# Two full-array matmuls more in each quad of a causal attention kernel

## The chip, the core and the metric

The kernel runs on one core of a Trainium2 chip. Its engines are TensorE (PE, its weight loads shown apart as PEld), VectorE (DVE), ScalarE (ACT), GpSimd (POOL) and SyncE (SP, which issues the DMAs). They run side by side and wait for one another by semaphores. The metric is the device time of one execution in microseconds, the median of several runs. TensorE's clock is granted at one of two levels, 1.2 and 2.4 GHz; the profile writes them as 0.50 and 1.00, and a stretch that has both shows a value in between.

## What is computed

Four layers on a batch of 8 sequences of 512 tokens with 128 features: a Hopfield-like attention, an attention with mixture of experts, a state-space layer, and the attention with experts once more. The change lies in the causal attention of the second and fourth layer, 16 heads of 8 features:

```python
scores = jnp.einsum('bhqd,bhkd->bhqk', q, k) / jnp.sqrt(jnp.float32(HD))
causal = jnp.tril(jnp.ones((s, s), dtype=bool))
scores = jnp.where(causal, scores, -jnp.inf)
attn = jax.nn.softmax(scores, axis=-1)
y = jnp.einsum('bhqk,bhkd->bhqd', attn, v)
```

## The kernel before

`attention` is called twice, for layer 2 and layer 4. It works in quads: four heads of one sequence, so 4 quads a sequence (a batch, `b`) and 32 quads a call. For the softmax, each row's largest score must be known first. TensorE computes scores with queries on the partitions (`maximum`, L967) into one of two PSUM banks `m0` and `m1`, and VectorE takes their largest and writes it to `top`. A quad has 12 such maxima, n = 0 to 11, listed in `TOPS`: n = 0 to 3 hold two heads each and get their mask by one more matmul (L971, a 128x128 identity as weights); n = 4 to 7 have 384 keys and n = 8 to 11 have 512, and there VectorE masks while it reads (L1075). The two banks take turns: TensorE may write maximum n once VectorE has read n - 2 (the wait on `m_read`). After n = 11 the tops are transposed on TensorE (`turn`, L979, it needs all twelve), copied by VectorE (L1086) and shifted by DMA into a row of the queries `qs`, so that the second pass of scores has them subtracted.

That second pass (`scores`, L995) has keys on the partitions and goes to `s`; ScalarE takes the exponential (L945), GpSimd clears what the mask forbids (L930), and TensorE multiplies with the values (`product`, L1009, one for each of four key blocks). VectorE divides by the sums (L1092, L1096, L1101), and in the last quad of each batch it transposes the result once more (`to_features`, L1108, between n = 9 and n = 10).

The order on TensorE is written out by hand in `quad`: for key block kb it issues the scores of block kb + 1 and the first two maxima of kb's three between them, then the product of kb, then the third maximum. So n = 2, 5, 8 and 11 each stand right behind a product. The maxima belong to the quad two ahead (`LEAD`). Two quads' maxima are computed ahead of the loop, which then runs 32 quads a call, the last two without maxima. TensorE works through its queue strictly in that order.

Of the kernel before, what the change touches and what calls it, by code (L numbers as in the profile page):

```python
# [398 lines left out]
def hopfield(nc, name, v, q_stack, k_stack, wt, spread, state_parts, parts):  # L399
# [6 lines left out]
    with Scope(nc, name) as sc:  # L406
# [21 lines left out]
        TOPS = [(j, qt) for j in range(4) for qt in range(NT)]  # L428
        TURN = len(TOPS)

        def fixed(c):
            return isinstance(c, int)
# [5 lines left out]
        def pairs(c):  # L438

            return [(k, kb) for kb in range(NT) for k in kinds(c)]  # L440
# [32 lines left out]
        def has_tops(c, g, back=0):  # L473

            return not fixed(c) or LAG <= QUADS * c + g + LEAD - back < LAG + NQ

        def tops(c, g):

            return (c - 2, g + LEAD) if g + LEAD < QUADS else (c - 1, g + LEAD - QUADS)

        def use(q, n):
            return (TURN + 1) * (QUADS * q[0] + q[1]) + n

# [12 lines left out]
        with nc.Block() as block:  # L496

            @block.sync
            def _(sp):
# [23 lines left out]
                def shift(b, g):  # L523

                    sp.wait_ge(m_read, use((b, g), TURN) + 1)
                    sp.wait_ge(set_up, 2 * RING)
# [85 lines left out]
            def _(pe):  # L612
# [12 lines left out]
                def turn(c, g):  # L625

                    q = tops(c, g - 1) if g else (c - 2, 1)
                    pe.wait_ge(m_read, use(q, TURN))
                    pe.transpose(m_ps[(g + 1) % 2][0:4 * NT, 0:P],
# [33 lines left out]
                def slot(c, g):  # L663
                    n = len(pairs(c))
                    each = TURN // n
                    taken = range(each) if has_tops(c, g) else ()
# [23 lines left out]
            def _(dve):  # L690
# [11 lines left out]
                def turned(c, g):  # L702

                    q = tops(c, g - 1) if g else (c - 2, 1)
                    dve.wait_ge(m_done, use(q, TURN) + 1)
                    if not fixed(c) or QUADS * c + g - LAG + 1 >= 2:
# [86 lines left out]
def attention(nc, name, v, q_stack, k_stack, wt, spread, parts):  # L793
# [5 lines left out]
    with Scope(nc, name) as sc:  # L799
        qs = [sc.sb(f"qs{i}", [P, 2, S], BF16) for i in range(RING)]  # L800
# [7 lines left out]
        identb, future = sc.sb("identb", [P, P], BF16), sc.sb("future", [P, P], BF16)  # L808
# [16 lines left out]

        TOPS = [((par, par + 2), qt) for qt in range(2) for par in range(2)] + [((j,), qt) for qt in range(2, NT) for j in range(4)]
        TURN = len(TOPS)
        M_AHEAD = 2
        AHEAD = RING

# [12 lines left out]
        def use(i, n):  # L843

            return (TURN + 1) * i + n
# [11 lines left out]
        with nc.Block() as block:  # L857

            @block.sync
            def _(sp):  # L860
# [16 lines left out]
                def shift(b, g):  # L877

                    i, r = b * QUADS + g, g % RING
                    sp.wait_ge(m_read, M_AHEAD + use(i, TURN) + 1)  # L880
                    sp.wait_ge(set_up, RING)
# [69 lines left out]
            def _(pe):  # L951
                pe.sem_inc(scored, NU * AHEAD)
                pe.sem_inc(weighed, NT * AHEAD)
                pe.sem_inc(m_done, M_AHEAD)

                def maximum(b, g, n):

                    i, r, (heads, qt) = b * QUADS + g, g % RING, TOPS[n]
                    keys = (qt + 1) * P
                    if n == 0:  # L960
                        pe.wait_ge(ld[r], LOADS * 16 * (b + 1))
                    pe.wait_ge(m_read, M_AHEAD + use(i, n) - 2 + 1)
                    m = m_ps[use(g, n) % 2]
                    pair = len(heads) == 2
                    for k, j in enumerate(heads):
                        at, to = slice(TILE * (j % 2), TILE * (j % 2 + 1)), k * keys
                        mm = pe.matmul(m[:, to:to + keys], qs[r][at, j // 2, qt * P:(qt + 1) * P],  # L967
                                       ks[r][at, j // 2, 0:keys], start=(k == 0), stop=not pair, skip_group_check=True)
                    if pair:
                        diagonals = m[:, 0:2 * keys].rearrange("p (k c) -> p k c", c=keys)[:, :, qt * P:keys]  # L970
                        mm = pe.matmul(diagonals, identb[:, :], future[:, :].unsqueeze(1).to_broadcast([P, 2, P]),  # L971
                                       start=False, stop=True, skip_group_check=True)
                    mm.then_inc(m_done, 1)

                def turn(b, g):

                    i = b * QUADS + g
                    pe.wait_ge(m_read, M_AHEAD + use(i, TURN))
                    pe.transpose(m_ps[use(g, TURN) % 2][0:4 * NT, 0:P],  # L979
# [33 lines left out]
                def quad(b, g, ahead):  # L1013

                    last = not ahead and g + 1 == QUADS
                    each = TURN // NT
                    for kb in range(NT):
                        tops = range(kb * each, (kb + 1) * each) if ahead else ()
                        soon = [u for u in range(NU) if UNITS[u][0] == (kb + 1) % NT]
                        if kb + 1 == NT and last:  # L1020
                            soon = []
                        for k in range(2):
                            for u in soon[k:k + 1]:
                                if kb + 1 < NT:
                                    scores(b, g, u)
                                else:
                                    scores(*later(b, g, 1), u)
                            if kb == 0 and k == 0 and (ahead or g + LEAD == QUADS):
                                turn(*later(b, g, LEAD - 1))
                            for m in tops[k:k + 1]:  # L1030
                                maximum(*later(b, g, LEAD), m)
                        product(b, g, kb)
                        for m in tops[2:]:
                            maximum(*later(b, g, LEAD), m)
# [6 lines left out]
                for g in range(LEAD):  # L1041
                    if g:
                        turn(0, g - 1)
                    for n in range(TURN):
                        maximum(0, g, n)
# [5 lines left out]
            def _(dve):  # L1051
                NM.lead(dve)
                FM.lead(dve)
                dve.sem_inc(m_read, M_AHEAD)
                for r in range(RING):
# [9 lines left out]
                def maximum(b, g, n):  # L1065
                    i, (heads, qt) = b * QUADS + g, TOPS[n]
                    keys = (qt + 1) * P
                    dve.wait_ge(m_done, M_AHEAD + use(i, n) + 1)
                    m = m_ps[use(g, n) % 2]
# [1387 lines left out]
def program(nc, x_dram, pack_a, pack_f, pack_s, out):  # L2457
# [4 lines left out]
    with Scope(nc, "all") as sc:  # L2462
# [5 lines left out]
        def causal(name, spread, parts, way_out=None):  # L2468
            causal_prepare(nc, name, x, h, v, wt, stacks[0], stacks[1], parts, way_out)
            attention(nc, name + "_attn", v, stacks[0], stacks[1], wt, spread, parts)  # L2470
            out_and_experts_prepare(nc, name, x, h, spread, rows, planes, logits, wt)
# [101 lines left out]
```

## Time and profile before

| | |
|---|---|
| median of 3 runs | 2910.28 us (2906.55 to 2910.72) |
| the profiled execution | 2913.81 us, span 2912.1 us |
| mean granted clock over the span | 0.808 |
| busy: TensorE, VectorE, ScalarE, GpSimd | 69%, 71%, 44%, 28% |
| causal attention, layer 2 | about 882 to 1240 us of the span |
| causal attention, layer 4 | about 2336 to 2696 us of the span |

The profile has one row for each instruction or group of like instructions: the line of the kernel, the engine, the tile written and the tiles read, shapes, and in brackets how long the engine sat idle before it and which instruction released it. A view by stretches gives the busy time of each engine in each stretch and the granted clock (PEclk). Matmuls are pipelined and their ends are modelled, so what a matmul costs its queue is read from where the next one starts.

### The profile page before, as it was taken

How to read it: one execution, taken by the hardware profiler on the slowest of the kernel's cores; microseconds unless marked ns; L12 is line 12 of the kernel's file. 1: busy time of each engine (PE TensorE's matmuls, PEld its weight loads, DVE VectorE, ACT ScalarE, POOL GpSimd, SP SyncE). 2: the span in 40 equal slices, each digit the busy share in tenths (PEclk: the TensorE clock that was granted, in tenths of full speed). 3: DMA queues.
4: the chain of work that ended last, by engine and by line, in shares of the span. 5: the costliest groups of instructions: out<-in, count | busy, mean ns of one | idle time of the engine just before them, and what ended most of it. 6: DMA issues, size and time to landing. Idle time of an engine off the chain costs nothing. (4 is left out here: it accounts for less than half of the span.)

```text
span 2912.1 us, 44043 instructions
## 1 busy us (share of the span) xinstructions
PE 2005.7 (69%) x10732; PEld 680.4 (23%) x10732; DVE 2075.6 (71%) x4301; ACT 1270.2 (44%) x1555; POOL 802.6 (28%) x992
## 2 busy tenths in 40 slices
PE   4479999998657888762226767676676578887622
PEld 2211222211222222242111111111123222222421
DVE  6647777788577878667258889898945777876671
ACT  5778999985432545400023333333223334554000
POOL 2200000000131323210225666666611313333102
PEclk8799999999777999855657677777688779998555
DMA  4332111210141111120300000000001411110203
GB/s 150 92 91 59 55 56 56 59 38 27 54 118 49 46 46 42 34 87 0 106 0 0 1 0 0 0 0 0 0 1 41 127 44 46 46 46 30 87 0 105
DMA packets 131987, 133.56 MB, mean 46 GB/s; under 512 B 18240, under 2 KB 120768, under 8 KB 131648
## 3 DMA queue, kind: packets, MB, share of 16 engines
q1 hardware_dynamic: 130624, 129.95, 15.4%
q0 software_dynamic: 1280, 2.62, 0.3%
q8 instruction: 38, 0.62, 0.1%
q14 instruction: 45, 0.37, 0.0%
HBM read 68.80 MB, written 57.02 MB: 43 GB/s over the span
## 5 line engine op out<-in xcount | busy, mean ns | idle before, releaser
L606 ACT ACTIVATE h_pr<-h_s 128x1024 f32<-128x1024 f32 x512 | 498.0, 1022 | 97.5 <-PE h_s L645 86.1
L945 ACT ACTIVATE layer_attn_pr<-layer_attn_s 128x1024 f32<-128x1024 f32 (+2 forms) x384 | 327.6, 881 | 341.3 <-PE layer_attn_s L995 340.9
L699 DVE TENSOR_REDUCE h_top<-h_m 128x1 f32<-128x512 f32 x512 | 333.3, 680 | 105.0 <-PE h_m L622 104.1
L2333 POOL TENSOR_TENSOR all_v<-ss_st,ss_c_sb 128x512 f32<-128x512 f32 x256 | 345.2, 1351 | 213.9 <-DVE ss_st L2270 212.5
L930 POOL TENSOR_SCALAR_AFFINE_SELECT layer_attn_pr<-layer_attn_pr 128x256 f32<-128x256 f32 (+1 forms) x384 | 185.5, 483 | 502.6 <-ACT layer_attn_pr L945 502.4
L1075 DVE CUSTOM_DVE_ANT_0 layer_attn_masked_m<-layer_attn_m,layer_attn_ramp 128x384 bf16<-128x384 f32 (+1 forms) x512 | 303.4, 614 | 20.1 <-PE layer_attn_m L967 13.0
L967 PE MATMUL layer_attn_m<-layer_attn_ks,layer_attn_qs 64*128 64x128 bf16 (+3 forms) x1024 | 283.2, 321 | 49.3 <-DVE layer_attn_top L1075 37.0
L2270 DVE TENSOR_TENSOR_SCAN ss_st<-ss_decay,ss_u 128x512 f32<-128x512 f32 x256 | 309.5, 1209 | 0.0
L658 PE MATMUL h_o<-h_pr,h_vq 128*32 128x512 f32 x2048 | 274.5, 608 | 0.5 <-ACT h_pr L606 0.5
L2038 PE MATMUL ss_u<-ss_stack,ss_spread 96*128 96x512 bf16 x256 | 117.4, 471 | 177.9 <-DVE ss_st L2270 177.8
L645 PE MATMUL h_s<-h_qs,h_ks 64*128 64x512 bf16 x1024 | 223.1, 386 | 6.9 <-ACT h_pr L606 5.6
L1071 DVE TENSOR_REDUCE layer_attn_top<-layer_attn_m 128x2 f32<-128x256 f32 (+1 forms) x256 | 142.9, 559 | 103.5 <-PE layer_attn_m L971 98.2
L2262 DVE TENSOR_TENSOR ss_u<-ss_fb,ss_u 128x512 f32<-128x512 f32 x256 | 174.0, 683 | 58.4 <-PE ss_u L2038 57.0
L1009 PE MATMUL layer_attn_o<-layer_attn_pr,layer_attn_vq 128*32 128x512 f32 (+3 forms) x2048 | 202.7, 469 | 4.3 <-POOL layer_attn_pr L930 4.0
L622 PE MATMUL h_m<-h_ks,h_qs 64*128 64x512 bf16 x512 | 190.9, 383 | 18.0 <-DVE h_top L699 17.5
L995 PE MATMUL layer_attn_s<-layer_attn_qs,layer_attn_ks 64*128 64x512 bf16 (+3 forms) x1024 | 178.9, 315 | 10.6 <-ACT layer_attn_pr L945 10.4
L587 POOL COPY h_vq<-all_v 128x128 f32<-128x128 f32 (+1 forms) x64 | 18.6, 293 | 526.4 <-PE h_o L658 526.4
L967 PEld LDWEIGHTS layer_attn_m<-layer_attn_ks,layer_attn_qs 64*128 64x128 bf16 x1024 | 85.9, 95 | 300.9 <-DVE layer_attn_top L1075 167.4
L645 PEld LDWEIGHTS h_s<-h_qs,h_ks 64*128 64x128 bf16 x1024 | 52.9, 93 | 257.9 <-ACT h_pr L606 224.2
L2048 PE MATMUL ss_y_ps<-all_v,space_wt_s 128*32 128x512 f32 x512 | 103.5, 894 | 5.7 <-POOL all_v L2333 4.7
L2169 ACT ACTIVATE ss_stack<-ss_m_ps 96x512 bf16<-96x512 f32 x64 | 37.8, 590 | 142.5 <-PE ss_m_ps L2029 142.5
L2038 PEld LDWEIGHTS ss_u<-ss_stack,ss_spread 96*128 96x128 bf16 x256 | 25.7, 102 | 312.7 <-DVE ss_st L2270 261.8
(347 smaller groups left out, 3061.5 us busy)
## 6 DMA issues: line engine op xcount, KB each, us to landing
layer_attn_qs<-stack_q SPq DMA_DIRECT2D x128, 98.0 KB
h_ks<-stack_k SPq DMA_DIRECT2D x128, 96.0 KB
stack_q<-heads_layer_q_part SPq DMA_DIRECT2D x96, 128.0 KB, 2.3
stack_k<-heads_layer_k_part SPq DMA_DIRECT2D x96, 128.0 KB, 2.3
layer_attn_ks<-stack_k SPq DMA_DIRECT2D x128, 96.0 KB
expert_planes<-layer_experts_in_zeros SPq DMA_DIRECT2D x16, 512.0 KB, 2.9
h_qs<-stack_q SPq DMA_DIRECT2D x64, 98.0 KB
stack_q<-heads_h_q_part SPq DMA_DIRECT2D x48, 128.0 KB, 2.3
```

The source lines that it names most:

```text
L606: act.activation(pr[2 * (p % 2) + p2][:, :, :], s_ps[p2][:, :, :], ACT.Exp, scale=1.0)\
L622: pe.matmul(m_ps[(g + n) % 2][:, :], qs[SECOND][q[1]][at, j // 2, qt * P:(qt + 1) * P], ks[SECOND][q[1]][at, j // 2, :], start=True, stop= ...
L645: mm = pe.matmul(s_ps[p2][:, par, :], ks[k][g][at, p2, kb * P:(kb + 1) * P], qs[k][g][at, p2, :], start=True, stop=True)
L658: mm = pe.matmul(o_of(g, c, k)[32 * j:32 * j + ONES, :], vq[parity(g, c, k)][:, kb, j, :], pr[2 * (p % 2) + j // 2][:, j % 2, :], start=(k ...
L699: dve.tensor_reduce(top[g % 2][:, j % 2, j // 2, qt:qt + 1], m_ps[(g + n) % 2][:, :], AX.X, ALU.max, negate=True).then_inc(m_read, 1)
L930: pool.affine_select(out=diag, in_=diag, compare_op=ALU.is_ge, fill=0.0, base=0, pattern=pattern, channel_multiplier=-1).then_inc(masked, 1)
L945: act.activation(pr_of(g, u)[:, :, 0:w], s_ps[u % 2][:, :, 0:w], ACT.Exp, scale=SCALE)\
L967: mm = pe.matmul(m[:, to:to + keys], qs[r][at, j // 2, qt * P:(qt + 1) * P], ks[r][at, j // 2, 0:keys], start=(k == 0), stop=not pair, ski ...
L1009: mm = pe.matmul(o_ps[g % 2][32 * j:32 * j + ONES, lo:S], vq[g % 2][:, kb, j, :], p, start=(kb == 0), stop=(kb == NT - 1), skip_group_chec ...
L1075: dve.tensor_tensor_reduce(out=masked_m[n % 2][:, 0:keys], in0=m[:, 0:keys], in1=ramp[:, S - keys:S], scale=-1.0, scalar=3e38, op0=ALU.add ...
L2270: dve.tensor_tensor_scan(out=st[j % STATES][:, :], data0=decay[f][:, :], data1=u_ps[BANK[j]][:, :], initial=0.0, op0=ALU.mult, op1=ALU.add ...
L2333: pool.tensor_tensor(hc[j % HC], st[j % STATES][:, :], c_sb[f][:, :], ALU.mult)\
```

## The change

Two of a quad's twelve maxima, n = 5 and n = 8, get one matmul more ahead of their own. It uses the 128x128 identity `identb` as weights and the first 512 columns of all 128 rows of the quad's queries as moving data, in bf16, and writes the whole bank that the maximum's own matmul then overwrites. Nothing reads what it wrote. It stands behind the wait for the bank and raises no semaphore. There are 2 x 32 x 2 = 128 of them in an execution.

```diff
         TURN = len(TOPS)
+        FILLED = (5, 8)
...
                     pair = len(heads) == 2
+                    if n in FILLED:
+                        pe.matmul(m[:, :], identb[:, :], qs[r][:, 0, :], start=True, stop=True, skip_group_check=True)
                     for k, j in enumerate(heads):
```

The lines below the change move down by three (L967, L971, L979, L995 and L1009 become L970, L974, L982, L998 and L1012); L967 is then the line of the new matmul.

TensorE's queue in a quad of the loop, around n = 5. `o` is written by the products, `m` by the maxima, `s` by the scores. Before:

```order
L1009 MATMUL layer_attn_o<-layer_attn_pr,layer_attn_vq 32x384 [waits layer2_attn_masked]
L1009 MATMUL layer_attn_o<-layer_attn_pr,layer_attn_vq 32x384 x3
L962 REGISTER_ALU
L967 MATMUL layer_attn_m<-layer_attn_ks,layer_attn_qs 128x384 [waits layer2_attn_m_read]
L995 MATMUL layer_attn_s<-layer_attn_qs,layer_attn_ks 128x128 [waits layer2_attn_exped]
L995 MATMUL layer_attn_s<-layer_attn_qs,layer_attn_ks 128x128 x3
L962 REGISTER_ALU
L967 MATMUL layer_attn_m<-layer_attn_ks,layer_attn_qs 128x384 [waits layer2_attn_m_read]
L962 REGISTER_ALU
L967 MATMUL layer_attn_m<-layer_attn_ks,layer_attn_qs 128x384 [waits layer2_attn_m_read]
```

and now:

```order
L1012 MATMUL layer_attn_o<-layer_attn_pr,layer_attn_vq 32x384 [waits layer2_attn_masked]
L1012 MATMUL layer_attn_o<-layer_attn_pr,layer_attn_vq 32x384 x3
L963 REGISTER_ALU
L967 MATMUL layer_attn_m<-layer_attn_qs,layer_attn_identb 128x512 [waits layer2_attn_m_read]
L970 MATMUL layer_attn_m<-layer_attn_ks,layer_attn_qs 128x384
L998 MATMUL layer_attn_s<-layer_attn_qs,layer_attn_ks 128x128 [waits layer2_attn_exped]
L998 MATMUL layer_attn_s<-layer_attn_qs,layer_attn_ks 128x128 x3
L963 REGISTER_ALU
L970 MATMUL layer_attn_m<-layer_attn_ks,layer_attn_qs 128x384 [waits layer2_attn_m_read]
L963 REGISTER_ALU
L970 MATMUL layer_attn_m<-layer_attn_ks,layer_attn_qs 128x384 [waits layer2_attn_m_read]
```

The matmul with the identity as weights has come between the product of key block 1 and n = 5, it carries the wait for the bank, and n = 5, the scores of the last key block, and n = 6 and 7 come behind it.

The same queue further on, around n = 8. Before:

```order
L1009 MATMUL layer_attn_o<-layer_attn_pr,layer_attn_vq 32x256 [waits layer2_attn_masked]
L1009 MATMUL layer_attn_o<-layer_attn_pr,layer_attn_vq 32x256 x3
L962 REGISTER_ALU
L967 MATMUL layer_attn_m<-layer_attn_ks,layer_attn_qs 128x512 [waits layer2_attn_m_read]
L989 ISA [waits layer2_attn_loaded1]
L990 ISA [waits layer2_attn_shift1]
L995 MATMUL layer_attn_s<-layer_attn_qs,layer_attn_ks 128x512 [waits layer2_attn_exped]
L995 MATMUL layer_attn_s<-layer_attn_qs,layer_attn_ks 128x512
L962 REGISTER_ALU
L967 MATMUL layer_attn_m<-layer_attn_ks,layer_attn_qs 128x512 [waits layer2_attn_m_read]
```

and now:

```order
L1012 MATMUL layer_attn_o<-layer_attn_pr,layer_attn_vq 32x256 [waits layer2_attn_masked]
L1012 MATMUL layer_attn_o<-layer_attn_pr,layer_attn_vq 32x256 x3
L963 REGISTER_ALU
L967 MATMUL layer_attn_m<-layer_attn_qs,layer_attn_identb 128x512 [waits layer2_attn_m_read]
L970 MATMUL layer_attn_m<-layer_attn_ks,layer_attn_qs 128x512
L992 ISA [waits layer2_attn_loaded1]
L993 ISA [waits layer2_attn_shift1]
L998 MATMUL layer_attn_s<-layer_attn_qs,layer_attn_ks 128x512 [waits layer2_attn_exped]
L998 MATMUL layer_attn_s<-layer_attn_qs,layer_attn_ks 128x512
L963 REGISTER_ALU
L970 MATMUL layer_attn_m<-layer_attn_ks,layer_attn_qs 128x512 [waits layer2_attn_m_read]
```

Again the new matmul stands right behind the product, here of key block 2, and n = 8, the next quad's scores and n = 9 come after it. The other engines' instructions are as they were.

## Rows read from the trace of the kernel before

**Rows 1.** The page's head and its first part: busy time and share.

```profile
span 2912.1 us, 44043 instructions
...
PE 2005.7 (69%) x10732; PEld 680.4 (23%) x10732; DVE 2075.6 (71%) x4301; ACT 1270.2 (44%) x1555; POOL 802.6 (28%) x992
```

**Rows 2.** Stretches, both attentions: length, busy PE, PEld, DVE, ACT, POOL, clock, DMA.

```profile
882.00:1240.00 358.00, 298.89 (x2215) 92.47 (x2213) 266.28 (x781) 164.55 (x192) 103.72 (x224) 0.91 0.14 41
2336.00:2696.00 360.00, 297.23 (x2221) 93.98 (x2220) 266.22 (x781) 173.91 (x201) 104.02 (x224) 0.92 0.14 41
```

**Rows 3.** Order of time, DVE, one quad at full clock: start, duration, instruction.

```profile
961.29 1.45 DVE L1071 TENSOR_REDUCE layer_attn_top<-layer_attn_m 128x2 f32<-128x512 f32 x2 [1.11 <-PE layer_attn_m L971]
...
963.74 0.55 DVE L1075 CUSTOM_DVE_ANT_0 layer_attn_masked_m<-layer_attn_m,layer_attn_ramp 128x384 bf16<-128x384 f32 x1
...
965.04 0.55 DVE L1075 CUSTOM_DVE_ANT_0 layer_attn_masked_m<-layer_attn_m,layer_attn_ramp 128x384 bf16<-128x384 f32 x1
...
965.72 0.69 DVE L1075 CUSTOM_DVE_ANT_0 layer_attn_masked_m<-layer_attn_m,layer_attn_ramp 128x512 bf16<-128x512 f32 x1
...
971.32 0.69 DVE L1071 TENSOR_REDUCE layer_attn_top<-layer_attn_m 128x2 f32<-128x512 f32 x1 [1.11 <-PE layer_attn_m L971]
```

**Rows 4.** Order of time, PE, the same quad.

```profile
963.09 0.33 PE L967 MATMUL layer_attn_m<-layer_attn_ks,layer_attn_qs 64*128 64x384 bf16 x1
...
964.62 0.64 PE L1009 MATMUL layer_attn_o<-layer_attn_pr,layer_attn_vq 128*32 128x256 f32 x8
965.19 0.39 PE L967 MATMUL layer_attn_m<-layer_attn_ks,layer_attn_qs 64*128 64x512 bf16 x1
...
968.44 0.28 PE L979 MATMUL layer_attn_m<-all_wt,layer_attn_top 128*16 128x128 f32 x1 [0.74 <-DVE layer_attn_top L1075]
...
968.87 0.28 PE L971 MATMUL layer_attn_m<-layer_attn_future,layer_attn_identb 128*128 128x256 bf16 x1
969.08 0.34 PE L995 MATMUL layer_attn_s<-layer_attn_qs,layer_attn_ks 64*128 64x384 bf16 x2
```

**Rows 5.** Groups by shape, PE, 920 to 1039 us: busy, mean ns, idle.

```profile
L967 PE MATMUL layer_attn_m<-layer_attn_ks,layer_attn_qs 64*128 64x512 bf16 x48 | 18.5, 386 | 2.5 <-DVE layer_attn_top L1075 2.3
L967 PE MATMUL layer_attn_m<-layer_attn_ks,layer_attn_qs 64*128 64x384 bf16 x48 | 16.0, 333 | 6.2 <-DVE layer_attn_top L1075 4.1
```

**Rows 6.** Stretches, one slow quad each, from copy L1086 to the next.

```profile
903.75:918.17 14.42, 13.08 (x72) 3.35 (x71) 7.30 (x21) 5.89 (x8) 3.66 (x9) 0.56 0.11 30
...
1040.11:1054.40 14.29, 12.95 (x71) 3.39 (x69) 8.39 (x25) 5.18 (x6) 2.79 (x7) 0.55 0.12 35
...
1166.35:1180.67 14.32, 12.98 (x71) 3.39 (x69) 8.39 (x25) 5.18 (x6) 2.79 (x7) 0.55 0.11 35
2359.29:2372.46 13.17, 11.35 (x72) 3.17 (x71) 7.26 (x22) 5.85 (x8) 3.66 (x9) 0.71 0.11 32
...
2413.39:2426.54 13.15, 11.81 (x71) 3.29 (x69) 8.38 (x24) 5.18 (x6) 2.78 (x6) 0.61 0.13 41
...
2620.33:2634.69 14.36, 13.02 (x71) 3.39 (x69) 8.39 (x24) 5.18 (x6) 2.78 (x6) 0.55 0.12 34
```

**Rows 7.** Order of time, PE, in the slow quad 1040.11 to 1054.40.

```profile
1043.92 0.40 PE L971 MATMUL layer_attn_m<-layer_attn_future,layer_attn_identb 128*128 128x256 bf16 x1
1044.25 0.61 PE L995 MATMUL layer_attn_s<-layer_attn_qs,layer_attn_ks 64*128 64x256 bf16 x4
...
1047.41 0.50 PE L967 MATMUL layer_attn_m<-layer_attn_ks,layer_attn_qs 64*128 64x384 bf16 x1
...
1048.68 0.50 PE L967 MATMUL layer_attn_m<-layer_attn_ks,layer_attn_qs 64*128 64x384 bf16 x1 [0.56 <-DVE layer_attn_top L1075]
...
1050.12 0.60 PE L967 MATMUL layer_attn_m<-layer_attn_ks,layer_attn_qs 64*128 64x512 bf16 x1
```

**Rows 8.** Order of time, DVE and then PE, just ahead of that slow quad.

```profile
1037.61 0.71 DVE L1108 STREAM_TRANSPOSE layer_attn_feat<-layer_attn_tokn 128x512 f32<-128x512 f32 x1
...
1039.58 0.38 PE L979 MATMUL layer_attn_m<-all_wt,layer_attn_top 128*16 128x128 f32 x1 [1.21 <-DVE layer_attn_top L1075]
```

## The prediction

> **What bounds the kernel now.** I read the page's busy times first: VectorE is busy for 71% of the span and TensorE for 69% [rows 1], so no engine bounds the whole, and the stage has to be looked at by itself. The two attentions take 358 and 360 us at a mean clock of 0.91 and 0.92 [rows 2]: for some of that time TensorE has only 1.2 GHz. Then I read one quad at full clock in order of time. VectorE reads its first two-head maximum of 512 columns at 961.29 and the next quad's at 971.32, so a quad takes 10.03 us [rows 3]. Within it the two engines take turns. From n = 2 to n = 11 VectorE has work nearly all the time and TensorE waits for banks. Then `turn` waits for n = 11, idle 0.74 us [rows 4], and TensorE runs turn, masked pairs, scores and the first product while VectorE sits 1.11 us [rows 3]. It is one chain that passes between them: a delay of VectorE in the first part or of TensorE in the second lengthens the quad.
>
> The slow stretches come next. Beside the starts of the two calls (14.42 and 13.17 us), four quads take 14.29, 14.32, 13.15 and 14.36 us at a clock of 0.55 to 0.61 [rows 6]. Against 10.03 that is 4.26 + 4.29 + 3.12 + 4.33 = 16.0 us: what the two calls lose to falls of the clock once it has risen. All four follow the last quad of a batch, the one in which VectorE transposes the result between n = 9 and n = 10 (L1108, one of the four is shown); there `turn` has TensorE idle for 1.21 us and not 0.74 [rows 8]. There are 8 such quads in a call, 16 in all.
>
> **What one added matmul costs TensorE's queue, at full clock.** No row shows 512 columns with 128x128 weights. The nearest is the mask matmul L971, with the same weights and 256 columns: it starts at 968.87 and the scores behind it at 969.08, so 0.21 us [rows 4]. The further 256 columns are priced from the maxima: 386 ns for 512 and 333 ns for 384 columns, 53 ns for 128 [rows 5], so 0.106. Sum 0.32 us. Of L971's 0.21 its own 256 columns are 0.106; the other 0.10 is the change of weights behind it, which is thus not hidden.
>
> The Trainium skill, TensorE: Matmul & The Clock Gate, Part 2, says that the queue pulls a weight load ahead of running matmuls where the row groups don't conflict or the load goes to the background buffer. If that held here an added matmul would cost its 0.21 of columns alone, a quad below 0.25 and the forecast 2950; L971's row speaks against it.
>
> **Behind n = 5.** The added matmul pushes n = 5 from 963.09 to 963.41, and its end from 963.42 to 963.74. Where VectorE does wait for a maximum, at n = 8, it starts 0.14 us after the matmul's end (965.19 + 0.39 to 965.72) [rows 3, 4]. So VectorE could start n = 5 at 963.88; it starts now at 963.74 [rows 3]. Of 0.32 us, 0.18 lies beside the read of n = 4, and 0.14 is delay. n = 6, n = 7, and the product of key block 2 behind them inherit it, since n = 7 waits for the read of n = 5.
>
> **Behind n = 8.** Here is no cover. VectorE ends n = 7 at 965.04 + 0.55 = 965.59 and starts n = 8 at 965.72: it waits already. n = 8's matmul starts at 965.19, right behind the product that began at 964.62 [rows 3, 4]; it is TensorE's queue that holds it, not the bank. So the full 0.32 is delay. From there VectorE goes without a gap to n = 11, `turn` waits for n = 11, and all of the next quad for `turn`. The scores queued behind go to ScalarE, which is busy for 44% [rows 1], and its exponentials shift with the quad. So a quad at full clock costs 0.14 + 0.32 = **0.46 us**, 10.49 us for 10.03. Bounds: 0.25 a quad if weight changes are hidden (0.21 twice, less 0.18), 0.64 if n = 5 has no cover (0.32 twice).
>
> **At half clock.** L971 at 1043.92 to the scores at 1044.25 is 0.33; 384 and 512 columns take 0.50 and 0.60 [rows 7], so 256 more are 0.20: 0.53 for one added matmul. In a slow quad TensorE is busy for 12.95 of 14.29 us [rows 6] and idles 0.56 for VectorE ahead of n = 7 [rows 7]. I take the full 1.06 a quad; the low bound, if that idle time takes up one of them, is 0.5.
>
> **The sum with the falls as they are.** 64 quads: 4 ahead of the loops and the 2 starts run mostly at half clock, 4 are the falls, 54 are at full clock. 54 x 0.46 + 10 x 1.06 = 24.8 + 10.6 = 35.4 us. From the profiled execution, 2913.81 us, that gives 2949.2. The median of the runs is 2910.28, 3.5 below it, so 2945.7.
>
> **What the falls do.** This is the part that no row prices. For the change: it gives TensorE full-array work in each quad, in the half in which it waits for VectorE. Against it: the longest idle stretch of a quad, the one ahead of `turn`, gets nothing. Both new matmuls come before n = 9, and `turn` still waits for VectorE's n = 11, so the 0.74 and 1.21 us stay [rows 4, 8]. And the quad gets longer with the same real work. So I expect falls to stay. Their number can lie between 0 and one in each of the 16 batch-end quads, or more if other quads fall too. Now 4 of 16 fall, on which quad depends on where the fall meets the quad, and a quad of another length meets it differently; I take the middle of 0 and 16, eight. A fall costs 16.0 / 4 = 4.0 us, and 0.6 more since added matmuls cost 1.06 there and not 0.46. Four more falls: 18.4 us. 2945.7 + 18.4 = **2964 us**. With 5 to 16 falls it is 2950 to 3001; with the bounds of 0.25 and 0.64 in 54 quads, 11 us less or 10 more.
>
> **The rivals.** *The clock holds.* The full-array work keeps the clock up and no quad falls. Then 58 x 0.46 + 6 x 1.06 - 16.0 = 17.1 us, 2910.3 + 17.1 = 2927: still slower, since 0.46 in each quad is more than the falls cost now. For it: only 4 of the 60 quads of the loops that still compute maxima fall today. Against it: the idle time ahead of `turn`. With falls between 0 and 4 the time is 2927 to 2946.
>
> *Cheap matmuls and a clock that holds: faster.* If the delay of VectorE is 0.1 us a quad and not 0.46, because the weights load beside the product, n = 8 has slack that the rows of one quad don't show, or the chain takes it up elsewhere, and all falls go, the sum is 64 x 0.1 - 16.0 = -9.6, 2901 us. It decides at 16.0 / 64 = 0.25 us a quad, just my lower bound. If the starts also gain (4.39 and 3.14 us over 10.03), 2893. For it: nothing but the 0.18 us that n = 5 has. Against it: the 0.13 us that VectorE waits ahead of n = 8 already.
>
> *The clock falls far more often.* If the lengthened quad meets a fall in every second quad, 30 in all, 26 more falls are 120 us: 3065. For it: each quad keeps a stretch of idle TensorE, and the falls of today show that such a quad can lose the clock. Against it: from 1054.40 to 1166.35 no quad is slow [rows 6], which is eleven quads of 10.03 or somewhat more in a row.
>
> That the full-array matmuls don't do what such fillers can be for, hold the clock, is part of the forecast itself.
>
> **How the numbers follow.** Forecast, 5 to 16 falls: 0.45. Clock holds or falls stay as few as now: 0.22. Far more falls: 0.18. Cheap matmuls: 0.15, of which 0.11 is faster and 0.04 within 0.2%. From the second case 0.02 more is within 0.2% (at 0.25 a quad and no falls). A measurement of this kernel can tell about 0.2%, 6 us, from no change. So faster 0.11, same 0.06, slower 0.83. The range leaves out the faster end of the cheap case below 2905 and the upper half of the many falls: 2905 to 3050.
>
> **What would show it.** In the profile after: the added matmul starts right behind a product and n = 8 starts 0.32 us later; VectorE's idle time ahead of n = 8 grows from 0.13 to about 0.45 and ahead of n = 5 from nothing to 0.14; a quad at full clock takes 10.49 us; `turn` still idles 0.7 us or more; and the number of quads above 13 us in rows by quad says which rival it is. The prediction is wrong if a quad at full clock stays under 10.28 us, or if the quads above 13 us are none or more than half.

## The result, and the profile after

The changed kernel takes 2960.97 us, the median of four runs (2957.09 to 2973.48). Before took 2910.50 beside it (2906.55 to 2915.93), so the ratio is 1.018, with an interval of 1.0145 to 1.0214: slower, by 1.5 to 2.1%. Forecast were 2964 us and a range of 2905 to 3050. The time is close, but one step behind it missed, as the rows show.

The page's head and busy times of after, against [rows 1]:

```profile
span 2955.3 us, 44299 instructions
...
PE 2043.8 (69%) x10860; PEld 695.0 (24%) x10860; DVE 2086.2 (71%) x4301; ACT 1269.5 (43%) x1555; POOL 800.1 (27%) x992
```

The span is 43.2 us longer (2955.3 for 2912.1), with 128 matmuls more on TensorE. Where the 43.2 lie, stretches tell. The columns are length, busy PE, PEld, DVE, ACT, POOL, clock, DMA share, GB/s. Of before, first a batch of four quads at full clock, then what I call the loop of each call: from the third quad's copy of the turned maxima to the last, 29 quads, without the start of the call.

```profile
958.84:999.42 40.58, 34.42 (x278) 11.13 (x277) 32.67 (x97) 20.60 (x24) 12.93 (x28) 1.00 0.16 46
918.17:1221.25 303.08, 258.58 (x2003) 82.02 (x2001) 237.60 (x703) 149.43 (x174) 93.52 (x204) 0.95 0.15 43
2372.46:2675.41 302.95, 257.01 (x2003) 82.41 (x2001) 237.32 (x703) 156.96 (x181) 93.82 (x203) 0.96 0.15 43
```

The same of after, then the second quad of each call, a long slow quad and a short one (these four are stretches like those of [rows 6]):

```profile
1142.27:1184.77 42.50, 36.20 (x287) 11.91 (x285) 33.53 (x97) 20.59 (x24) 12.76 (x28) 1.00 0.15 44
917.05:1240.53 323.48, 278.29 (x2061) 88.25 (x2059) 243.28 (x703) 149.14 (x174) 92.42 (x204) 0.94 0.14 41
2392.32:2716.58 324.26, 277.27 (x2061) 88.73 (x2059) 242.40 (x703) 156.65 (x181) 92.51 (x203) 0.94 0.14 41
904.76:917.05 12.29, 10.40 (x73) 3.07 (x73) 7.27 (x21) 5.85 (x8) 3.65 (x9) 0.84 0.12 33
2377.21:2392.32 15.11, 13.77 (x74) 3.54 (x73) 7.28 (x21) 5.78 (x8) 3.54 (x8) 0.58 0.10 28
1047.42:1061.42 14.00, 12.58 (x73) 3.42 (x71) 8.34 (x25) 5.06 (x6) 2.79 (x6) 0.63 0.13 39
1003.53:1015.31 11.78, 10.28 (x73) 3.13 (x71) 8.21 (x25) 5.14 (x6) 2.79 (x7) 0.86 0.15 46
```

The loops are 20.4 and 21.3 us longer; the first two quads of the calls are 1.6 longer together, and all else is the same (2255 us in both spans). The batch gives the delay: (42.50 - 40.58) / 4 = 0.48 us a quad at full clock.

A loop's other part are its slow quads, those in which the granted clock falls to its lower level for a time. Quads at full clock differ by their place in the batch (in after 10.39, 10.61, 10.40 and 11.09 us from copy to copy), so I count a slow quad's excess over the quad of its place. In before the excesses are those of four quads, 16.5 us with some tenths beside them. After has 16 slow quads, 31.0 us together: four long ones (13.81 to 14.00 us, like the 14.00 at clock 0.63 above) and twelve short ones (11.77 to 12.52, like the 11.78 at 0.86). So the loops' 41.7 us are 14.5 from falls, and the 27.2 that remain are delay, 0.47 for each of 58 quads.

TensorE in order of time, one quad of after at full clock (columns: start, duration, instruction, idle time ahead of it), against [rows 4]:

```profile
975.78 0.39 PE L967 MATMUL layer_attn_m<-layer_attn_qs,layer_attn_identb 128*128 128x512 bf16 x1
976.10 0.33 PE L970 MATMUL layer_attn_m<-layer_attn_ks,layer_attn_qs 64*128 64x384 bf16 x1
...
977.46 0.64 PE L1012 MATMUL layer_attn_o<-layer_attn_pr,layer_attn_vq 128*32 128x256 f32 x8
978.04 0.39 PE L967 MATMUL layer_attn_m<-layer_attn_qs,layer_attn_identb 128*128 128x512 bf16 x1
978.36 0.39 PE L970 MATMUL layer_attn_m<-layer_attn_ks,layer_attn_qs 64*128 64x512 bf16 x1
...
981.61 0.28 PE L982 MATMUL layer_attn_m<-all_wt,layer_attn_top 128*16 128x128 f32 x1 [0.74 <-DVE layer_attn_top L1078]
```

Each added matmul holds the maximum behind it for 0.32 us (975.78 to 976.10, 978.04 to 978.36), and the idle time ahead of `turn` is still 0.74. VectorE in that quad, against [rows 3]:

```profile
975.98 0.52 DVE L1078 CUSTOM_DVE_ANT_0 layer_attn_masked_m<-layer_attn_m,layer_attn_ramp 128x384 bf16<-128x384 f32 x1
...
976.58 0.56 DVE L1078 CUSTOM_DVE_ANT_0 layer_attn_masked_m<-layer_attn_m,layer_attn_ramp 128x384 bf16<-128x384 f32 x1
...
978.89 0.69 DVE L1078 CUSTOM_DVE_ANT_0 layer_attn_masked_m<-layer_attn_m,layer_attn_ramp 128x512 bf16<-128x512 f32 x1 [0.24 <-PE layer_attn_m L970]
...
986.48 0.52 DVE L1078 CUSTOM_DVE_ANT_0 layer_attn_masked_m<-layer_attn_m,layer_attn_ramp 128x384 bf16<-128x384 f32 x1
```

From one n = 4 to the next it is 10.50 us (975.98 to 986.48); this is one quad, and the mean of the batch is 10.63 us for 10.15 before. Within it n = 5 starts 0.60 us behind n = 4, for 0.46 before (963.28 and 963.74). VectorE waits for n = 8 in the brackets. Over a batch of four quads the group of the 512-column maxima (n = 8 to 11, 16 instructions) shows it; before, then after (columns: count, busy, mean ns, idle ahead and its releaser):

```profile
L1075 DVE CUSTOM_DVE_ANT_0 layer_attn_masked_m<-layer_attn_m,layer_attn_ramp 128x512 bf16<-128x512 f32 x16 | 10.5, 687 | 0.4
```

```profile
L1078 DVE CUSTOM_DVE_ANT_0 layer_attn_masked_m<-layer_attn_m,layer_attn_ramp 128x512 bf16<-128x512 f32 x16 | 10.5, 688 | 1.2 <-PE layer_attn_m L970 1.2
```

The wait grew from 0.1 to 0.3 us a quad.

### The profile page after: what moved, and what is told of

It reads as the page before. It is cut to its first block and busy times, and to the rows that moved or that the text cites. A ratio compares the mean times of both kernels' runs of the same rounds, so it can differ in the third digit from the quotient of the medians.

```text
span 2955.3 us, 44299 instructions
## 1 busy us (share of the span) xinstructions
PE 2043.8 (69%) x10860; PEld 695.0 (24%) x10860; DVE 2086.2 (71%) x4301; ACT 1269.5 (43%) x1555; POOL 800.1 (27%) x992
## 5 line engine op out<-in xcount | busy, mean ns | idle before, releaser
L970 PE MATMUL layer_attn_m<-layer_attn_ks,layer_attn_qs 64*128 64x128 bf16 (+3 forms) x1024 | 275.6, 323 | 52.0 <-DVE layer_attn_top L1078 47.3
L1012 PE MATMUL layer_attn_o<-layer_attn_pr,layer_attn_vq 128*32 128x512 f32 (+3 forms) x2048 | 211.1, 486 | 4.0 <-POOL layer_attn_pr L931 3.8
L998 PE MATMUL layer_attn_s<-layer_attn_qs,layer_attn_ks 64*128 64x512 bf16 (+3 forms) x1024 | 169.1, 318 | 10.6 <-ACT layer_attn_pr L946 10.4
L970 PEld LDWEIGHTS layer_attn_m<-layer_attn_ks,layer_attn_qs 64*128 64x128 bf16 x1024 | 86.2, 96 | 259.0 <-DVE layer_attn_top L1078 124.2
```

The costliest lines, as they stand in the source:

```text
L1012: mm = pe.matmul(o_ps[g % 2][32 * j:32 * j + ONES, lo:S], vq[g % 2][:, kb, j, :], p, start=(kb == 0), stop=(kb == NT - 1), skip_group_chec ...
```

## The experiments

Open were three things: whether the delay adds up from the two places as worked out; whether the falls come from the idle time ahead of `turn`, which the change leaves alone, or from the longer quad; and whether it matters how much of the array works. Each expectation names its theory and its rival, and some tell falls by the time at the lower clock: by length and clock, the short slow quad above (11.78 us at 0.86) holds about 3.3 us of it and the long one (14.00 at 0.63) about 10.4. Added matmuls write what nothing reads, as in the change. Each group of kernels had its own runs of before: medians 2910.42, 2912.98 and 2913.14 us. The table sums up what follows. "Quad" is a batch of four at full clock over four, less 10.145 (for the quads of `stretch` alone, four single ones). Slow quads are those over 1 us above their place, within the loops; long ones are over 2.8 us above it. In stretch and turn1 one slow quad is the first of the first loop, into which the low clock of the start still runs. The change and turn2 were profiled twice, the others once.

| kernel | median us | ratio (interval) | quad, us | slow quads (long) | their excess, us |
|---|---|---|---|---|---|
| before | 2910.28 | 1 | 0 | 4 (4) | 16.5 |
| the change | 2960.97 | 1.018 (1.0145 to 1.0214) | +0.48 | 16 (4) | 31.0 |
| n5_only | 2948.21 | 1.0127 (1.0109 to 1.0144) | +0.16 | 13 (8) | 39.5 |
| n8_only | 2932.23 | 1.0077 (1.0060 to 1.0094) | +0.32 | 8 (0) | 13.1 |
| thin | 2937.93 | 1.0081 (1.0051 to 1.0111) | +0.23 | 9 (3) | 18.7 |
| turn2 | 2896.54 | 0.9953 (0.9938 to 0.9968) | 0 | 0 | 0 |
| stretch | 2959.42 | 1.0156 (1.0139 to 1.0173) | +0.23 | 16 (11) | about 46 |
| both | 2928.50 | 1.0053 (1.0036 to 1.0070) | +0.48 | 1 (0) | 1.5 |
| turn1 | 2901.40 | 0.9961 (0.9946 to 0.9976) | 0 | 4 (1) | 8.5 |
| thin_turn2 | 2905.08 | 0.9968 (0.9957 to 0.9980) | 0 | 0 | 0 |

The batches are of the first call. In the second call the four kernels with matmuls ahead of `turn` (turn2, both, turn1, thin_turn2) have one longer quad in each batch, by 0.23 to 0.54 us; turn2 below shows why.

**n5_only: the first place alone.**

```diff
-        FILLED = (5, 8)
+        FILLED = (5,)
```

> Only the added matmul ahead of n = 5 is kept. Theory (price by cover: 0.14 us a quad at n = 5, and falls of the clock that come from TensorE's idle time ahead of the turn): quads at full clock of 10.17 us, VectorE's wait ahead of n = 8 stays near 0.12 us; 64 x 0.14 = 9 us and falls for 15 to 30 us as against 16 before: 2915 to 2935. Rival (n = 5 lies in slack altogether): quads of 10.03 us and a time within 6 us of before.

The batch of four, one loop and one slow quad (columns as above):

```profile
1138.69:1179.89 41.20, 36.13 (x282) 11.57 (x281) 33.43 (x97) 20.61 (x24) 12.77 (x28) 1.00 0.15 45
920.46:1238.63 318.17, 280.83 (x2032) 86.38 (x2030) 243.07 (x703) 149.51 (x174) 92.43 (x203) 0.91 0.14 41
...
1004.60:1019.29 14.69, 13.35 (x72) 3.47 (x70) 8.39 (x24) 5.18 (x6) 2.78 (x6) 0.56 0.11 34
```

(41.20 - 40.58) / 4 = 0.16 us a quad, for 0.14 worked out ahead. VectorE's wait ahead of n = 8 was to stay near 0.12 us and is gone; in that batch:

```profile
L1078 DVE CUSTOM_DVE_ANT_0 layer_attn_masked_m<-layer_attn_m,layer_attn_ramp 128x512 bf16<-128x512 f32 x16 | 10.5, 687 | 0.0
```

VectorE's own product between n = 6 and n = 7 takes 460 ns here for 294 before (the part on the cover shows it for the change), so VectorE has a part in the 0.16. The time is above the 2915 to 2935 expected: 58 x 0.16 = 9 us of the 38 over before are delay, and falls are the larger part, 39.5 us for the 15 to 30 expected. One matmul, where VectorE was nearly covered, brought 13 slow quads. Four of them are the second quad of one fall, as here, where the clock stays at 0.50 across the copy at 1064.55:

```profile
1052.00:1068.00 16.00, 14.82 (x75) 3.59 (x72) 8.39 (x24) 5.18 (x6) 3.55 (x8) 0.50 0.10 28
```

So these are nine falls.

**n8_only: the second place alone.**

```diff
-        FILLED = (5, 8)
+        FILLED = (8,)
```

> Only the added matmul ahead of n = 8 is kept. Theory: it has no cover, so quads at full clock of 10.35 us, VectorE's wait ahead of n = 8 about 0.44 us, 64 x 0.32 = 20 us, with falls for 15 to 30 us: 2928 to 2948. Rival (the two share one stall, so that one of them alone costs nearly all of the 0.47 us): quads of 10.45 us or more, 2940 to 2960.

```profile
1043.34:1085.21 41.87, 34.67 (x283) 11.79 (x281) 32.67 (x97) 20.60 (x24) 12.92 (x28) 1.00 0.15 45
916.18:1224.06 307.88, 255.65 (x2032) 85.58 (x2030) 237.24 (x703) 149.31 (x174) 93.27 (x203) 0.98 0.15 43
...
1085.21:1096.96 11.75, 9.97 (x72) 3.02 (x70) 8.13 (x24) 5.14 (x6) 2.73 (x7) 0.85 0.15 46
```

(41.87 - 40.58) / 4 = 0.32: no cover, as worked out. VectorE's group of 512-column maxima now waits the full price, in that batch:

```profile
L1078 DVE CUSTOM_DVE_ANT_0 layer_attn_masked_m<-layer_attn_m,layer_attn_ramp 128x512 bf16<-128x512 f32 x16 | 10.5, 687 | 1.7 <-PE layer_attn_m L970 1.7
```

That is 0.43 a quad for 0.1, and 0.16 + 0.32 is the 0.48 of the change. The slow quads are twice as many as before, but all short (11.72 to 12.88 us), and cost less together, 13.1 us for the 15 to 30 expected. The profiled execution (2926.87 us) was the fastest of its four.

**thin: both places, 32 of 128 columns of the array.**

```diff
-                        pe.matmul(m[:, :], identb[:, :], qs[r][:, 0, :], start=True, stop=True, skip_group_check=True)
+                        pe.matmul(m[0:32, :], identb[:, 0:32], qs[r][:, 0, :], start=True, stop=True, skip_group_check=True)
```

> The two added matmuls stay at n = 5 and n = 8 with all 512 columns and 128 rows, but load only 32 columns of the identity as weights, so they take TensorE's queue for nearly the same time with a quarter of the array. Theory (the delay lengthens the quad; the full array's work in the change shortens a fall but does not prevent it): quads at full clock of 10.3 to 10.5 us, as many falls as with the change but mostly of 10 us and more and not 3.4, so as slow as the change or slower: 2955 to 3010. Rival (falls depend on the quad's length alone): falls as short as with the change and a time of 2945 to 2962.

```profile
1088.61:1130.11 41.50, 35.70 (x287) 11.90 (x285) 33.29 (x98) 20.60 (x24) 12.76 (x28) 1.00 0.16 45
919.66:1228.21 308.55, 266.21 (x2061) 87.15 (x2059) 241.28 (x703) 149.38 (x174) 92.57 (x204) 0.97 0.15 43
```

The quad is only 0.23 us longer, and the time, 2937.93 us (2921.18 to 2943.33), lies below both expected ranges. Rows of an added matmul ahead of n = 5 show why, of thin and then the weight load of the change:

```profile
976.38 0.85 PE L1012 MATMUL layer_attn_o<-layer_attn_pr,layer_attn_vq 128*32 128x384 f32 x8
977.05 0.38 PE L967 MATMUL layer_attn_m<-layer_attn_qs,layer_attn_identb 128*32 128x512 bf16 x1
...
976.87 0.09 PEld L967 LDWEIGHTS layer_attn_m<-layer_attn_qs,layer_attn_identb 128*32 128x32 bf16 x1 [0.34 <-DVE layer_attn_top L1074]
```

```profile
975.77 0.10 PEld L967 LDWEIGHTS layer_attn_m<-layer_attn_qs,layer_attn_identb 128*128 128x128 bf16 x1 [0.62 <-DVE layer_attn_top L1074]
```

The 32 columns of weights are loaded while the product still runs, 0.18 us ahead of their matmul, which starts 0.67 us behind the product's start. The change's 128 columns are loaded only just ahead of the matmul at 975.78, 0.79 behind the product's start (974.99). That is 0.12 us at each of two places, and 0.25 us is what the quad is shorter than the change's.

Nine slow quads take 18.7 us, 2.1 each for 1.9 in the change, and 3 of 9 are long for 4 of 16: that less of the array at work makes most falls long, fell. But the quad's length differs from the change as well as the array, and this run doesn't separate the two.

**turn2: two matmuls in the idle time ahead of `turn`, none at n = 5 and 8.**

```diff
                 def turn(b, g):
                     i = b * QUADS + g
+                    pe.wait_ge(m_read, M_AHEAD + use(i, TURN) - 1)
+                    for _ in range(2):
+                        pe.matmul(m_ps[use(g, TURN) % 2][:, :], identb[:, :], qs[g % RING][:, 0, :], start=True, stop=True, skip_group_check=True)
                     pe.wait_ge(m_read, M_AHEAD + use(i, TURN))
```

They write the bank that `turn` overwrites, once n = 10 has been read; `turn` itself waits for n = 11 as ever.

> No added matmul at n = 5 and n = 8; instead two of the same full-array matmuls ahead of the turn, into the turn's own bank once VectorE has read n = 10 from it, where TensorE idles 0.74 us before. Theory (that idle time is where the clock is lost, and it covers the matmuls): quads at full clock stay at 10.03 us, the four falls of the kernel before go or nearly all go: 2885 to 2900, faster than before. Rival (full-array matmuls do not hold the clock, or do not fit): four falls or more stay, or quads grow by 0.1 us or more: 2908 to 2925.

A batch of four and both loops:

```profile
957.16:997.74 40.58, 36.75 (x286) 11.59 (x285) 32.67 (x97) 20.60 (x24) 12.93 (x28) 1.00 0.16 46
916.51:1210.54 294.03, 266.30 (x2061) 84.07 (x2059) 236.87 (x703) 149.34 (x174) 93.60 (x204) 1.00 0.15 45
2356.57:2654.52 297.95, 265.04 (x2061) 84.03 (x2059) 236.57 (x703) 157.61 (x181) 93.91 (x203) 1.00 0.15 44
```

The batch is as long as before, 40.58, and both loops run at clock 1.00 without one slow quad. TensorE's groups by shape in that batch show why the quad pays nothing; before's `turn` in its batch, then turn2's added matmuls and `turn`:

```profile
L979 PE MATMUL layer_attn_m<-all_wt,layer_attn_top 128*16 128x128 f32 x4 | 1.1, 277 | 3.2 <-DVE layer_attn_top L1075 3.2
```

```profile
L980 PE MATMUL layer_attn_m<-layer_attn_qs,layer_attn_identb 128*128 128x512 bf16 x8 | 2.4, 384 | 0.7 <-DVE layer_attn_top L1078 0.6
...
L982 PE MATMUL layer_attn_m<-all_wt,layer_attn_top 128*16 128x128 f32 x4 | 1.1, 278 | 0.1
```

Of 3.2 us of idle time ahead of four turns 0.8 are left; the matmuls lie where TensorE waited for VectorE's last maximum. The time lies in the theory's range. The second loop gains less (5.0 us, not 9.05), since every fourth quad takes 10.45 instead of 10.01 there (ScalarE, then TensorE):

```profile
2466.13 1.28 ACT L945 ACT_TABLE_LOAD   x1 [1.74 <-PE layer_attn_s L998]
...
2468.51 0.34 PE L998 MATMUL layer_attn_s<-layer_attn_qs,layer_attn_ks 64*128 64x384 bf16 x2 [0.73 <-ACT layer_attn_pr L945]
2468.77 0.60 PE L980 MATMUL layer_attn_m<-layer_attn_qs,layer_attn_identb 128*128 128x512 bf16 x2
2469.22 0.27 PE L982 MATMUL layer_attn_m<-all_wt,layer_attn_top 128*16 128x128 f32 x1
```

In that quad ScalarE loads a table for 1.28 us, as it does once a batch in the second loop and never in the first. TensorE waits 0.73 us for ScalarE ahead of the scores, so the added matmuls come late and `turn` behind them.

**stretch: a longer quad, no matmul.** VectorE adds 352 columns into an unused tile ahead of n = 8.

```diff
+        pad = sc.sb("pad", [P, S])
...
+                    if n == 8:
+                        dve.tensor_tensor(pad[:, 0:352], ramp[:, 0:352], ramp[:, 0:352], ALU.add)
```

> No added matmul at all; VectorE adds 352 columns into a buffer that nothing reads, ahead of its n = 8, so that a quad gets 0.3 us longer as with the added matmul at n = 8 alone, without work for TensorE. Theory (a longer quad brings more falls; the full-array matmul at n = 8 shortens each to 3.4 us): quads at full clock of 10.3 to 10.4 us and six falls or more, nearly all of 10 us and more: 2935 to 2965, above the 2932 of n8_only. Rival (falls come from the added matmuls, not from the length): four falls, 2925 to 2934.

One loop, a long slow quad, and a quad at full clock:

```profile
918.47:1246.01 327.54, 277.65 (x2003) 84.62 (x2001) 249.97 (x733) 150.23 (x174) 93.24 (x203) 0.88 0.14 40
...
1015.36:1029.96 14.60, 13.26 (x71) 3.45 (x71) 8.91 (x25) 5.18 (x6) 3.19 (x8) 0.55 0.10 28
1029.96:1040.11 10.15, 8.62 (x71) 2.87 (x69) 8.39 (x26) 5.11 (x6) 3.14 (x7) 1.00 0.14 40
```

Quads at full clock take 10.15, 10.40, 10.14 and 10.84 us by place, 0.23 longer on the mean, as in thin. TensorE's work is before's, and 16 quads are slow, 11 of them long (nearly all were expected to be), about 46 us; the time is the theory's. So a quad that is longer by a quarter of a microsecond is enough to bring falls; no added matmul is needed. Its length is not separated from the idle time that TensorE gains with it. Thin has quads of the same length with two matmuls more in them, and loses 18.7 us in 9 slow quads: at one length, work for TensorE at n = 5 and n = 8 goes with fewer falls too. So turn2 doesn't show that it is the place ahead of `turn` that counts, and not only more work in a quad that gets no longer; two matmuls at another place that leave the length alone were not run.

**both: the change's diff and turn2's together.**

> The change as it is, and two of the same matmuls ahead of the turn as well. Theory (delay and clock are two separate terms): no quad loses the clock, quads at full clock stay at 10.50 us on average with 0.47 us more than before in each, so turn2's time plus 64 x 0.47 = 30 us: 2920 to 2936. Rival (the falls come with the longer quad whatever fills it): ten falls or more stay and the time is 2945 or above.

```profile
1003.51:1046.02 42.51, 37.54 (x291) 12.37 (x293) 33.53 (x98) 20.61 (x24) 12.77 (x28) 1.00 0.16 44
918.51:1227.89 309.38, 273.41 (x2090) 89.63 (x2117) 243.12 (x703) 149.32 (x174) 92.47 (x204) 0.99 0.15 43
```

The delay stays, 0.48 a quad, and one short slow quad is left where the theory had none; the time is in its range. Against turn2 it takes 32 us more, mostly delay (58 x 0.48 = 28). The change takes 32 us more than it by the medians and 28.8 in the profiled executions: 29.5 for its falls (31.0 - 1.5), 3.1 less since seven quads of the second loop take 10.94 us here for 10.50, and 2.1 in the starts and the rest. This splits the change's time with the idle stretch filled and not filled.

**turn1: one matmul ahead of `turn`.** Against turn2:

```diff
-                    for _ in range(2):
+                    for _ in range(1):
```

> One matmul ahead of the turn and not two, none at n = 5 and 8. Theory: half the fill; quads at full clock stay at 10.03 us, the second layer's quads that turn2 made 10.45 us become 10.2, and if one matmul is enough to hold the clock the time is 2888 to 2896. Rival (one is too little): two falls or more a call stay and the time is 2898 to 2912.

```profile
1044.65:1085.24 40.59, 34.74 (x280) 11.52 (x281) 32.69 (x98) 20.60 (x24) 12.93 (x28) 1.00 0.16 46
...
2559.65:2574.14 14.49, 13.13 (x72) 3.50 (x72) 8.82 (x26) 5.61 (x7) 3.59 (x9) 0.56 0.13 36
```

Four slow quads and 8.5 us of excess, half of before's: one matmul there lessens the falls and is not enough to end them. One of the four is the first of the first loop (the clock is 0.50 from 919.64 to 923.79), and the second loop has only one, for the two or more that the rival expected. The time is the rival's.

**thin_turn2: two matmuls ahead of `turn`, 32 columns of the array.**

```diff
-                        pe.matmul(m_ps[use(g, TURN) % 2][:, :], identb[:, :], qs[g % RING][:, 0, :], start=True, stop=True, skip_group_check=True)
+                        pe.matmul(m_ps[use(g, TURN) % 2][0:32, :], identb[:, 0:32], qs[g % RING][:, 0, :], start=True, stop=True, skip_group_check=True)
```

> The two matmuls ahead of the turn with 32 columns of weights and not 128: TensorE is as busy by the queue, with a quarter of the array. Theory (a fall answers to the array's work, not to an idle queue): falls stay, four or more, and the time is 2903 to 2920. Rival (any matmul in that idle time holds the clock): no falls, 2888 to 2900.

```profile
917.08:1211.23 294.15, 266.32 (x2061) 84.00 (x2059) 236.93 (x703) 149.36 (x174) 93.64 (x203) 1.00 0.15 45
2365.43:2664.09 298.66, 265.75 (x2061) 83.91 (x2059) 236.67 (x703) 157.62 (x181) 93.97 (x203) 1.00 0.15 44
```

No slow quad: a quarter of the array's columns holds the clock as well as all of them, so the theory that the array's work decides fell. The time, though, is in the theory's range and above the rival's. What it has over turn2 lies not in the loops (592.8 us for 592.0): in the profiled executions the second call's first two quads take 27.8 us for 24.4, and all outside the loops and these first quads takes 4.4 more. That last part differs by 7.3 us between the two profiled executions of turn2.

**Again.** turn2 and the change were run once more.

> The two matmuls ahead of the turn once more, in more rounds and with a profile of its own. Theory (it holds the clock in every execution): no falls again, 0.994 to 0.997 of the time before. Rival (the first profile was luck, and the clock's falls differ between executions): two falls or more, and a ratio above 0.998 or open.

> The change once more, with a profile of its own. Theory (the falls follow from the quad's length and order): again 12 to 18 falls, most of 3.4 us, quads at full clock of 10.50 us, 1.015 to 1.021 of the time before. Rival (their number is a matter of the execution): under 9 or over 20 falls.

turn2 took 2896.29 us, ratio 0.9945 (0.9932 to 0.9958), again without a slow quad. It is faster than before and than the change. The change took 2965.73, 1.0178 (1.0163 to 1.0193), with slow quads at the same 16 places of the two loops, their lengths within 0.05 us. What differed within the attentions is the start of the first call: its first two quads took 27.7 us for 24.1, and the one behind them, the loop's first, was slow too (11.86). So the starts vary between executions, and the falls farther on did not.

## Why the prediction was right, and where it was not

By the prediction's own terms, in the profiled executions (2913.81 us before, 2957.09 after):

| term | predicted, us | measured, us |
|---|---|---|
| delay in 58 quads of the loops | 58 x 0.46 = 26.7 | 27.2 |
| falls in the loops, added | 8 x 4.6 - 16.0 = 20.8 | 31.0 - 16.5 = 14.5 |
| ahead of the loops and the starts | 6 x 1.06 = 6.4 | 1.6 |
| sum | 53.9 | 43.3 |

**The added matmul: right.** 0.32 us worked out, 0.32 in the rows (978.04 to 978.36). The rule of the Trainium skill, TensorE: Matmul & The Clock Gate, Part 2, that a weight load is pulled ahead of running matmuls under its conditions, does not show for the change's 128 columns: with hidden loads this would have been 0.21 us. It does show in thin, whose 32 columns are loaded beside the product, and there the quad grows by 0.23, near the bound of 0.25 that the prediction gave for hidden weights. (That bound makes the forecast 11 us less, 2953, and not the 2950 given for it.) In n8_only the quad grows by the whole 0.32.

**The cover: right.** n = 5 costs 0.16 for 0.14 and n = 8 0.32 for 0.32; the quad shown takes 10.50 for 10.49, and n5_only and n8_only show that the two add up. The 10.03 that the prediction started from is one quad, too; the mean is 10.15, and by their places the four falls of before cost 16.5 us and not 16.0. Two signs were off: VectorE's wait ahead of n = 5 was to be 0.14 and is 0.07, though n = 5 starts the 0.14 later, and ahead of n = 8 it was to be 0.45 and is 0.3. Where n = 5 is filled, the product of VectorE between n = 6 and n = 7 takes longer, which eats of the wait ahead of n = 8; in the change it costs no time, since VectorE still waits there. Before and after, in the batches above:

```profile
L1101 DVE TENSOR_TENSOR layer_attn_tokn<-layer_attn_tok,layer_attn_rden 128x128 f32<-128x128 f32 x4 | 1.2, 294 | 0.0
```

```profile
L1104 DVE TENSOR_TENSOR layer_attn_tokn<-layer_attn_tok,layer_attn_rden 128x128 f32<-128x128 f32 x4 | 1.8, 458 | 0.0
```

**The idle time ahead of `turn`: right in that it stays and the clock falls.** It is 0.74 us as before, and the clock did not hold. turn2 shows the other side: with that idle time filled no quad falls. Whether that is for the place or for more work in a quad of the same length stays open.

**The falls: the step that failed.** The prediction took eight falls at 4.6 us as the middle of 0 and 16. There are 16 slow quads at 31.0 / 16 = 1.9 us. Number and size were wrong in opposite directions, so that 31.0 stands near 8 x 4.6 = 36.8; 16 falls, the upper end of the forecast's case, would have been 73.6 at the price assumed. Nor are they one in each of the 16 batch-end quads, the most that the prediction counted with: 11 of the 16 follow a batch's last quad, and five are other quads, for which it had allowed without a price. The price came from four rows of before that were all long [rows 6], and nothing in that trace could show that falls get shorter. With a full matmul ahead of n = 8, 0 of 8 (n8_only) and 4 of 16 (the change) are long; without it 4 of 4 (before), 8 of 13 (n5_only) and 11 of 16 (stretch). But the kernels that have it are also those with the longest quads, so these counts don't separate the two; thin against stretch (3 of 9 and 11 of 16 at one length) shows only that the length alone doesn't decide. That a longer quad can raise the number is shown by stretch. The number follows neither the added length nor the added matmuls by themselves: 0.16 us brought 13 slow quads, 0.23 brought 9 and 16, 0.32 brought 8. On what number and length of the falls depend stays open.

**The starts: too dear.** 1.6 us for 6.4. Their second quads took 12.29 and 15.11 us for 14.42 and 13.17, and in the second execution of the change the first of them took 15.86: the spread of the starts is larger than the added work in them.

**The median.** Before's profiled execution lay 3.5 us above its median, after's 3.9 below its own. In the executions compared here the miss is 10.6 us, and the 3 us between 2964 and 2960.97 flatter the prediction.

**The rivals.** "The clock holds" (2927) did not happen; in both, where the clock holds but for one quad, the time is 2928.5. "Cheap matmuls" fell with the 0.48 a quad. "Far more falls" had 30 falls and 3065 us; there were about half as many, at less than half the price.

## What to carry to other kernels

Filler work costs what the engine behind it waits for: look for the place where the engine that gets it idles for somebody else at the very end of a chain (here ahead of `turn`: 0 us a quad in the first call, 0.44 in one quad of four in the second, and 0.5% faster in all, as no quad falls) and not where its queue already holds the next engine up (here n = 8, the full 0.32 us a quad). Where a clock falls now and then, count falls and measure their length apart, and don't price new ones by the few that a trace shows: a change of 0.23 us in the period moved the count of slow quads from 4 to 16.

## What the runs showed of the hardware that was not expected

- TensorE's granted clock falls to its lower level of 1.2 GHz in a loop in which the engine is busy for 85% of the time (258.58 of 303.08 us) and its wait ahead of `turn` is 0.74 us, and 1.21 in the last quad of a batch [rows 8]. The Trainium skill, TensorE: Matmul & The Clock Gate, Part 1, tells of a kernel whose short idle times between groups of matmuls make the clock go to and fro; this trace agrees.
- Two matmuls with 32 columns of weights in that idle time hold the clock like two with 128 (0 slow quads each). What of a matmul counts was not settled.
- Weights of 32 columns were loaded 0.18 us ahead of their matmul beside a running product of the same 128 rows, weights of 128 columns only just ahead of it (rows in thin). A matmul of 512 columns with them cost the quad 0.12 us less.
- Within the loops the falls came in the same quads in two executions of the change, with lengths that agree to 0.05 us.
- VectorE's product of 128x128 took 458 ns for 294 once it moved against GpSimd's work. In after it starts at 977.65, inside GpSimd's select of 977.39 to 978.03; in before that select ended 0.09 us after it began, and GpSimd's copy beside the rest of it (964.88 to 965.28) didn't lengthen it. That the overlap with the select is the cause is inferred from these places; no run varied it alone.
